# The gated second bias of the experts: from two TensorE products to eight VectorE operations

## The chip, the cores and the metric

The kernel runs on all eight cores of one Trainium2 chip. Each core takes one image of the batch and runs the same program; no core talks to another. The metric is the device time in microseconds of the slowest core. A profile shows one execution, taken on its slowest core. Its span runs from the first to the last instruction of that core.

## The reference, cut to what matters

The whole network is a chain of four blocks on 256 tokens of 96 channels per core: a Fourier filter with an MLP, a convolution block, attention with a binarised feed-forward, and attention with a mixture of four experts. The change touches only the last feed-forward. Its input is the normalised `t`, and its result is added to `t`, which is then the output of the kernel.

```python
def _L3_ffn_ref(x, gate_w, gate_b, w1, b1, w2, b2):
    scores = jnp.einsum('bsd,de->bse', x, gate_w) + gate_b
    probs = jax.nn.softmax(scores, axis=-1)
    topk_vals, topk_idx = jax.lax.top_k(probs, TOP_K)
    mask = jnp.sum(jax.nn.one_hot(topk_idx, NUM_EXPERTS, dtype=probs.dtype), axis=-2)
    masked = probs * mask
    masked = masked / (jnp.sum(masked, axis=-1, keepdims=True) + 1e-09)
    h = jax.nn.gelu(jnp.einsum('bsd,edh->ebsh', x, w1) + b1[:, None, None, :], approximate=False)
    y = jnp.einsum('ebsh,ehd->ebsd', h, w2) + b2[:, None, None, :]
    out = jnp.einsum('bse,ebsd->bsd', masked, y)
    return out
...
    t = t + _L3_ffn_ref(_ln_t(t), ...)
```

With gates g(s, e), the sum over experts of g(s, e) b2(e, d) is the part that the change computes in another way: it is 256 tokens x 96 channels, out of four gates per token and four bias rows.

## The kernel before, in words

The program is written engine by engine. Each engine has one list of instructions in the order of the code, and semaphores hold one engine back for another (`wait_ge`, `then_inc`). There is no planner and there are no loops on the chip; all Python loops are unrolled.

The residual stream `X` lies in SBUF as two halves of 128 tokens, 96 channels each. All weights come in packs by one queue of SyncE (L308 to L317), in the order in which they are used; the pack `l3`, for the last block, is the last. It holds among others the weights of the experts and the second bias, `e_b2`, as four rows of 96 numbers, one expert on each partition 0 to 3. After the loads SyncE waits for the final sums and stores each half of `X` (L319 to L322).

**The experts on TensorE (L665 to L716).** After the last normalisation is turned (`turn(MO)`), the gate scores and the first expert's up products are computed by halves (`gate_or_up`). Then for each expert `e` TensorE issues the up products of expert `e + 1` (`expert_up`, L682: three of 256 tokens), and the down products of expert `e` (`expert_down`, L691: for each half of the tokens three products that accumulate in one PSUM bank, six in all). Each fp32 product is two weight loads and two matmuls in the profile, so an up group shows x6 and a down group x12. Two further pieces stand in this list: `turn_gates` (L698) ahead of expert 1's down products, which transposes the gates of both halves so that the expert index lies on partitions, and `gate_bias` (L705) behind expert 2's down products, which multiplies the turned gates (4 x 128) with the four bias rows (4 x 96) for each half.

**ScalarE (L851 to L858)** applies Gelu with the first bias to the twelve up results, one instruction each, and copies the turned gates from PSUM to SBUF behind the seventh of them.

**VectorE (L1166 to L1215)** computes the gates in small operations (twelve counted steps), then adds for each expert and half the down product times the gate to `X` (L1207, `scalar_tensor_tensor`: (PSUM x gate) + X). An add of expert `e` waits for its down products and for the add of expert `e - 1` to the same half. Behind expert 2 it adds the bias product for both halves at once (L1213).

**Banks.** The down products of experts `e` and `e + 2` use the same two PSUM banks, so `expert_down(e)` waits from expert 2 on for the adds of expert `e - 2` (L687). The functions that the diff touches:

Of the kernel before, what the change touches and what calls it, by code (L numbers as in the profile page):

```python
# [17 lines left out]
ALU = mybir.AluOpType  # L18
ACT = mybir.ActivationFunctionType
# [3 lines left out]
HH, WW, C = 16, 16, 96  # L23
P = 128
TOK = HH * WW
HALVES = TOK // P
HID = 4 * C
HT = HID // P
# [39 lines left out]
NE = 4  # L68
GATE_STEPS = 12
GATE_EPS = 1e-9  # L70
LN_EPS = 1e-5


# [8 lines left out]
UP_XS, UP_L0, UP_CONV, UP_L1, UP_A2, UP_F2, UP_A3 = range(1, 8)  # L82
# [13 lines left out]
           "b_out": C, "n2_g": 1, "n2_b": 1, "w1": HID, "b1": HT, "w2": HT * C, "b2": C},  # L96
    "l2": {"w_qkv": QKV_W, "w_proj": C, "qw1": HID, "qw2": HT * C, "qb1": HT, "qb2": C, "top": 1, "low": 1},
    "l3": {"w_qkv": QKV_W, "w_proj": C, "b_proj": C, "gate_w": NE, "gate_b": NE, "rank": 2 * NE * NE,
           "e_b1": NE * HT, "e_b2": C, "e_w1": NE * HID, "e_w2": NE * HT * C},
}  # L100
WROWS = C + NB
TAP_ROWS = 9
# [13 lines left out]
def build_program(nc):  # L116
# [6 lines left out]
    with ctx:  # L123
        def sb(name, shape, dt=F32):
            return ctx.enter_context(nc.sbuf_tensor(name, shape, dt))

        def sem(name):
            return ctx.enter_context(nc.semaphore(name))

        psum = ctx.enter_context(nc.psum_tensor("psum", [P, 8, 512], F32))  # L130


        X = sb("X", [P, HALVES, C])
        pack = {n: sb(f"pack_{n}_sb", [PACK_ROWS[n], spots(w)[1]]) for n, w in PACKS.items()}

        def part(n, name, rows=P):
            lo, hi = spots(PACKS[n])[0][name]
            return pack[n][0:rows, lo:hi]
# [16 lines left out]
        e_w1 = part("l3", "e_w1", C).rearrange("p (e h) -> p e h", e=NE)  # L155
        e_w2 = part("l3", "e_w2").rearrange("p (e k c) -> p e k c", e=NE, k=HT)
        e_b1 = part("l3", "e_b1").rearrange("p (e k) -> p e k", e=NE)
# [3 lines left out]
        ident = ident_sb[:, :]  # L161
# [37 lines left out]
        score, gate_exp = sb("score", [P, HALVES, NE]), sb("gate_exp", [P, HALVES, NE])  # L199
        gate1, gate_all, euler = sb("gate1", [P, HALVES]), sb("gate_all", [P, HALVES]), sb("euler", [P, HALVES, NE])  # L200
        cmp_a, cmp_b = sb("cmp_a", [P, HALVES, NE * NE]), sb("cmp_b", [P, HALVES, NE * NE])
        gates, gates_t = sb("gates", [P, HALVES, NE]), sb("gates_t", [NE, TOK])
        warm = sb("warm", [P, WARM], BF16)
        idle = sb("idle", [P, 2])

# [22 lines left out]
        x_updated, bias_added = sem("x_updated"), sem("bias_added")  # L228
# [24 lines left out]
        qdown_filled, qy2_ready, qbounds, qunit_ready = sem("qdown_filled"), sem("qy2_ready"), sem("qbounds"), sem("qunit_ready")  # L253

        gate_filled, gate_step, gate_exp_ready = sem("gate_filled"), sem("gate_step"), sem("gate_exp_ready")
        gates_t_filled, gates_turned, gate_bias_filled = sem("gates_t_filled"), sem("gates_turned"), sem("gate_bias_filled")
        eup_filled, ehidden_ready, edown_filled = sem("eup_filled"), sem("ehidden_ready"), sem("edown_filled")
        e_added = sem("e_added")

        half = lambda t, n=P: slice(P * t, P * t + n)  # L260

# [14 lines left out]
        EUP_BANKS, GATE_BANK = 3, 7  # L276
# [48 lines left out]
        def _(pe):  # L325
            mm = nc.tensor.matmul
# [64 lines left out]
            for ri in (0, 1):  # L391
                for h in range(HALVES):
                    ins = mm(psum[0:C, DFT_BANK + ri, 0:POS], normed[:, h, :], dft[:, h, POS * ri:POS * ri + POS],
                             start=(h == 0), stop=(h == HALVES - 1))
# [75 lines left out]
            for t in range(HALVES):  # L470
                for k in range(PG):
                    ins = mm(psum[:, IDFT_BANK + t, 0:C], idft[:, k, half(t)],
                             filtered[:, k, :, :].rearrange("p n o -> p (n o)"), start=(k == 0), stop=(k == PG - 1))
# [7 lines left out]
            for n, name in enumerate(("on_g", "on_b")):  # L481
                for k in range(2):
                    ins = mm(psum[:, SUMS_BANK, C * n:C * n + C],
                             part("l1", name, C)[:, k:k + 1].broadcast_to([C, P]), w_out[:, k, :],
                             start=(k == 0), stop=(k == 1))
# [4 lines left out]
            for n, k in enumerate(PIECE_ORDER):  # L490
                pe.wait_ge(pieces_ready, n + 1)
                for dy in range(3):
                    ins = mm(psum[:, PIECE_BANKS[k], 0:INNER], pieces[:, k, dy:dy + HH, :].rearrange("p y x -> p (y x)"),  # L493
                             tap_w[:, k, dy, :], start=(dy == 0), stop=(dy == 2))
# [3 lines left out]
            for h in range(HALVES):  # L498
                pe.wait_ge(local_ready, h + 1)
                for t in range(HALVES):  # L500
                    ins = mm(psum[:, MIX_BANK + t, 0:INNER], mix[:, h, half(t)], local[:, h, :],
                             start=(h == 0), stop=(h == HALVES - 1))
# [3 lines left out]
            for k in range(2):  # L506
                for h in range(HALVES):
                    ins = mm(psum[0:C, RAW_BANK + k, 0:TOK], local[:, h, C * k:C * k + C], mix[:, h, :],
                             start=(h == 0), stop=(h == HALVES - 1))
# [6 lines left out]
            for t in range(HALVES):  # L516
                for k in range(2):
                    pe.wait_ge(raw_copied, k + 1)
                    ins = mm(psum[:, WOUT_BANK + t, 0:C], mixed_t[:, k, half(t)], scaled_out[:, k, :],
                             start=(k == 0), stop=(k == 1))  # L520
# [113 lines left out]
            for k in range(HT):  # L634
                mm(psum[:, QUP_BANKS[k], 0:TOK], ident, part("l2", "qb1")[:, k:k + 1].broadcast_to([P, TOK]),
                   start=True, stop=False)
# [14 lines left out]
            for k in range(HT):  # L651
                for t in range(HALVES):
                    pe.wait_ge(qh_ready, t + 1 if k == 0 else k + HALVES)
                    ins = mm(psum[:, QDOWN_BANK + t, 0:C], qh[:, k, half(t)], sign2[:, k, :], start=False, stop=(k == HT - 1))
# [37 lines left out]
                                 start=(k == 0), stop=(k == HT - 1))  # L692
                    ins.then_inc(edown_filled, 1)

            def turn_gates():
                pe.wait_ge(gate_step, GATE_STEPS)
                for t in range(HALVES):
                    ins = nc.tensor.transpose(psum[0:NE, GATE_BANK, half(t)], gates[:, t, :], ident)  # L698
                ins.then_inc(gates_t_filled, 1)

            def gate_bias():

                pe.wait_ge(gates_turned, 1)
                for t in range(HALVES):
                    ins = mm(psum[:, GATE_BANK, C * t:C * t + C], gates_t[:, half(t)], part("l3", "e_b2", NE),  # L705
                             start=True, stop=True)
                ins.then_inc(gate_bias_filled, 1)

            for e in range(NE):
                if e + 1 < NE:  # L710
                    expert_up(e + 1)
                if e == 1:
                    turn_gates()
                expert_down(e)
                if e == 2:
                    gate_bias()  # L716

        @block_ctx.scalar
        def _(act):
# [131 lines left out]
            for n in range(NE * HT):  # L851
                e, k = divmod(n, HT)
                act.wait_ge(eup_filled, n + 1)
                nc.scalar.activation(hidden[:, e, k, :], psum[:, n % EUP_BANKS, 0:TOK], ACT.Gelu,  # L854
                                     bias=e_b1[:, e, k:k + 1]).then_inc(ehidden_ready, 1)
                if n == 2 * HT:
                    act.wait_ge(gates_t_filled, 1)
                    nc.scalar.activation(gates_t[:, :], psum[0:NE, GATE_BANK, 0:TOK], ACT.Copy).then_inc(gates_turned, 1)  # L858

        @block_ctx.vector  # L860
        def _(dve):
# [201 lines left out]
            for k in range(HT):  # L1063
                ins = nc.vector.tensor_tensor(by_group(centred2[:, k, 0:QG * G2]), by_group(qw2[:, k, 0:QG * G2]),
                                              qmean[:, 1, :].unsqueeze(2).broadcast_to([P, QG, G2]), ALU.subtract)
# [61 lines left out]
            for k in range(HT):  # L1127
                dve.wait_ge(qup_filled, k + 1)
                ins = nc.vector.tensor_reduce(qpart[:, k:k + 1], psum[:, QUP_BANKS[k], 0:TOK], AX.X, ALU.max,
                                              apply_absolute_value=True)  # L1130
# [66 lines left out]
            gate(nc.vector.tensor_reduce(gate1[:, :], gates[:, :, :], AX.X, ALU.add))  # L1197
            gate(nc.vector.scalar_tensor_tensor(gate1[:, :], gate_all[:, :], GATE_EPS, gate1[:, :], ALU.mult, ALU.add))
            gate(nc.vector.reciprocal(gate1[:, :], gate1[:, :]))
            gate(nc.vector.tensor_tensor(gates[:, :, :], gates[:, :, :], spread_e, ALU.mult))  # L1200
            assert steps[0] == GATE_STEPS
            for e in range(NE):
                for t in range(HALVES):
                    dve.wait_ge(edown_filled, HALVES * e + t + 1)
                    if e:
                        dve.wait_ge(e_added, HALVES * (e - 1) + t + 1)
                    nc.vector.scalar_tensor_tensor(X[:, t, :], psum[:, edown_bank(e, t), 0:C],  # L1207
                                                   gates[:, t, e:e + 1], X[:, t, :], ALU.mult, ALU.add
                                                   ).then_inc(e_added, 1)
                if e == 2:  # L1210
                    dve.wait_ge(gate_bias_filled, 1)
                    dve.wait_ge(e_added, HALVES * (e + 1))
                    nc.vector.tensor_tensor(X[:, :, :], psum[:, GATE_BANK, 0:HALVES * C].rearrange("p (t c) -> p t c", t=HALVES),  # L1213
                                            X[:, :, :], ALU.add).then_inc(x_updated, 1)
                    dve.wait_ge(x_updated, HALVES * UP_A3 + 1)  # L1215

        @block_ctx.gpsimd
        def _(pool):
# [18 lines left out]
            nc.gpsimd.memset(stats[:, :, :, 6:8], 0.0).then_inc(eps_tuples, 1)  # L1237
            nc.gpsimd.memset(stats[:, :, :, 8:9], LN_EPS * C).then_inc(eps_tuples, 1)
            pool.wait_ge(eps_tuples, 2)
            nc.gpsimd.memset(stats[:, L1M, :, 8:9], LN_EPS * INNER).then_inc(eps_tuples, 1)  # L1240
            nc.gpsimd.memset(ones[:, :], 1.0).then_inc(ones_ready, 1)
# [175 lines left out]
```

## Time and profile before

| what | value |
|---|---|
| time, median of 3 runs | 99.54 us (99.54, 99.54, 100.17) |
| the profiled execution | 99.74 us |
| its span (core 7, the slowest; the others 97.3 to 97.8) | 98.0 us |
| TensorE busy in the span | 87.2 us (89%) |
| VectorE busy | 58.5 us (60%) |
| ScalarE busy | 41.1 us (42%) |
| GpSimd busy | 27.0 us (28%) |
| DMA | 6.27 MB |

The busy shares are averages over stages that differ much. The stretch of the experts is about the last 14 us of the span, and it must be read by itself: which engine works there without a gap, and which instruction the last store waits for.

### The profile page before, as it was taken

The numbers are of one execution on the slowest core, as the hardware profiler recorded it, in microseconds if no ns is written. First come the engines' busy times: TensorE is split into PE (matmuls) and PEld (weight loads), VectorE is DVE, ScalarE is ACT, GpSimd is POOL, SyncE is SP. The second block draws the span as 40 slices with busy tenths as digits, with TensorE's granted clock in tenths as the row PEclk, the third lists the DMA queues.
The fourth block names the chain that finished last, engine by engine and source line by source line (L and its number), as shares of the span: only waits on it lengthen the run. The fifth ranks groups of instructions, "written<-read, shape, count | busy, mean of one in ns | idle before, by whom it ended". The sixth has DMA issues, their size and how long they took to land.

```text
span 98.0 us, 1741 instructions; the slowest of 8 cores (97.3 to 98.0 us)
## 1 busy us (share of the span) xinstructions
PE 87.2 (89%) x621; PEld 61.6 (63%) x621; DVE 58.5 (60%) x202; ACT 41.1 (42%) x123; POOL 27.0 (28%) x58
## 2 busy tenths in 40 slices
PE   5939999999899997999979889799997988999990
PEld 2338464687589875947546656453663643998990
DVE  3419794585655487473994457757479637652141
ACT  4226154033420111863795710750349962456500
POOL 7404799341930353040010030004200204240000
PEclk9995899999999999999999999999999999999999
DMA  1799999983000000000000000000000000000001
GB/s 43 107 272 247 269 390 386 328 281 155 0 3 0 7 0 0 3 0 0 0 0 10 0 0 0 0 0 0 0 0 7 0 0 3 0 0 0 7 0 40
DMA packets 2052, 6.27 MB, mean 64 GB/s; under 512 B 490, under 2 KB 755, under 8 KB 1915
## 3 DMA queue, kind: packets, MB, share of 16 engines
q1 hardware_dynamic: 2025, 6.15, 20.9%
q8 instruction: 5, 0.08, 0.3%
q14 instruction: 4, 0.03, 0.1%
q10 hardware_dynamic: 18, 0.01, 0.0%
HBM read 6.05 MB, written 0.10 MB: 63 GB/s over the span
## 4 chain that ended last, share of the span: by engine, by line
PE 61%; DVE 13%; ACT 11%; DMA 5%; POOL 3%; issue 3%; SPq 0%; POOLq 0%; DVEq 0%
ACT probs L826 10%; PE psum L691 6%; DMA pack_dft_sb<-pack_dft 5%; PE psum L331 4%; PE psum L682 4%; PE psum L493 4%; PE psum L374 3%; POOL rstd L1223 3%; PE psum L578 3%; PE psum L543 3%; DVE normed L880 3%; PE psum L341 3%; PE psum L382 3%; DVE stats L869 2%; PE psum L559 2%
## 5 line engine op out<-in xcount | busy, mean ns | idle before, releaser
L1223 POOL TENSOR_TENSOR rstd<-moments,exponent 128x1 f32<-128x1 f32 x18 | 9.9, 564 | 34.5 <-DVE moments L872 29.0
L331 PE MATMUL psum<-warm 128*64 128x512 bf16 x58 | 17.3, 423 | 1.0 <-POOL warm L1233 1.0
L826 ACT ACTIVATE probs<-psum,nmax 128x128 f32<-128x128 f32 (+1 forms) x24 | 9.7, 444 | 2.6 <-DVE nmax L1081 2.6
L331 PEld LDWEIGHTS psum<-warm 128*64 128x64 bf16 x58 | 6.0, 120 | 7.6 <-issue 3.1
L569 PE MATMUL psum<-ident,probs 128*128 128x128 f32 x36 | 6.6, 291 | 1.6 <-ACT probs L826 1.2
L1081 DVE TENSOR_REDUCE nmax<-psum 128x1 f32<-128x128 f32 (+1 forms) x24 | 6.5, 346 | 1.2 <-PE psum L559 1.2
L737 ACT ACT_TABLE_LOAD x5 | 6.4, 1283 | 1.4 <-PEq L1412 1.4
L854 ACT ACTIVATE hidden<-psum,pack_l_sb 128x256 f32<-128x256 f32 x12 | 5.2, 471 | 3.5 <-PE psum L682 2.0
L569 PEld LDWEIGHTS psum<-ident,probs 128*128 128x128 f32 x36 | 3.7, 140 | 4.4 <-ACT probs L826 4.0
L341 PE MATMUL psum<-ident,normed 128*96 128x128 f32 x14 | 4.3, 310 | 1.9 <-DVE normed L880 1.6
L691 PE MATMUL psum<-pack_l_sb,hidden 128*128 128x96 f32 x48 | 6.0, 275 | 0.0
L691 PEld LDWEIGHTS psum<-pack_l_sb,hidden 128*128 128x128 f32 x48 | 5.8, 192 | 0.2
L1303 POOL COPY rec_wide<-rec 128x128 f32<-128x128 f32 (+1 forms) x4 | 1.1, 264 | 17.0 <-DVE rec L1094 17.0
L1257 POOL TENSOR_TENSOR by_im<-pack_w_sb,spectrum_im 96x576 f32<-96x576 f32 (+1 forms) x4 | 5.0, 1259 | 2.5 <-ACT spectrum_im L760 2.0
L341 PEld LDWEIGHTS psum<-ident,normed 128*96 128x96 f32 x14 | 1.7, 124 | 6.2 <-DVE normed L880 6.2
L1088 DVE COPY probs_t<-psum 128x384 f32<-128x384 f32 x10 | 5.1, 540 | 0.9 <-PE psum L569 0.9
L826 ACT ACTIVATION_READ_ACCUMULATOR probs<-psum,nmax 128x1 f32 x24 | 5.5, 230 | 0.0
L1207 DVE SCALAR_TENSOR_TENSOR X<-psum,gates,X 128x96 f32<-128x96 f32 x8 | 2.4, 316 | 5.1 <-PE psum L691 5.0
L869 DVE BATCH_NORM_STATS2 stats<-psum 128x6 f32<-128x96 f32 x10 | 2.5, 254 | 4.2 <-PE psum L382 2.5
L682 PE MATMUL psum<-normed_t,pack_l_sb 96*128 96x256 f32 x18 | 4.5, 388 | 0.0
L945 DVE TENSOR_TENSOR by_re<-pack_w_sb,psum 104x576 f32<-104x576 f32 (+1 forms) x5 | 4.2, 869 | 0.5 <-DMA pack_w_sb<-pack_w 0.5
L493 PE MATMUL psum<-tap_w,pieces 97*128 97x192 f32 x24 | 4.2, 330 | 0.0
(195 smaller groups left out, 174.1 us busy)
## 6 DMA issues: line engine op xcount, KB each, us to landing
pack_l_sb<-pack_l SPq DMA_DIRECT2D x1, 1754.0 KB, 17.7
pack_l_sb<-pack_l SPq DMA_DIRECT2D x1, 789.5 KB, 11.6
pack_w_sb<-pack_w SPq DMA_DIRECT2D x3, 234.0 KB
pack_l_sb<-pack_l SPq DMA_DIRECT2D x1, 674.5 KB, 13.4
pack_w_sb<-pack_w SPq DMA_DIRECT2D x1, 468.0 KB
pack_l_sb<-pack_l SPq DMA_DIRECT2D x1, 385.0 KB, 9.0
pack_m_sb<-pack_m SPq DMA_DIRECT2D x1, 337.5 KB, 9.7
pack_dft_sb<-pack_dft SPq DMA_DIRECT2D x1, 295.0 KB, 5.3
```

The lines of the kernel that those rows point to most:

```text
L331: mm(psum[0:WARM, bank, :], warm[:, :], warm[:, :].unsqueeze(1).broadcast_to([P, 512 // WARM, WARM]), start=True, stop=True)
L341: nc.tensor.transpose(psum[0:C, turn_banks[l][t], 0:P], normed[:, t, :], ident).then_inc(turn_filled, 1)
L493: ins = mm(psum[:, PIECE_BANKS[k], 0:INNER], pieces[:, k, dy:dy + HH, :].rearrange("p y x -> p (y x)"), tap_w[:, k, dy, :], start=(dy == 0 ...
L569: ins = nc.tensor.transpose(psum[:, PROBS_TURN[h], half(n)], probs[:, h, half(n)], ident)
L682: mm(psum[:, n % EUP_BANKS, 0:TOK], e_w1[:, e, half(k)], normed_t[:, :], start=True, stop=True).then_inc(eup_filled, 1)
L691: ins = mm(psum[:, edown_bank(e, t), 0:C], hidden[:, e, k, half(t)], e_w2[:, e, k, :], start=(k == 0), stop=(k == HT - 1))
L737: nc.scalar.activation(idle[:, 1:2], idle[:, 0:1], f)
L826: ins = nc.scalar.activation(probs[:, h, cols], psum[:, SCORE_BANKS[h], cols], ACT.Exp, bias=nmax[:, t, h:h + 1], accum_out=prob_sums[:, t ...
L854: nc.scalar.activation(hidden[:, e, k, :], psum[:, n % EUP_BANKS, 0:TOK], ACT.Gelu, bias=e_b1[:, e, k:k + 1]).then_inc(ehidden_ready, 1)
L1081: ins = nc.vector.tensor_reduce(nmax[:, t, h:h + 1], psum[:, SCORE_BANKS[h], cols], AX.X, ALU.max, negate=True)
L1088: nc.vector.tensor_copy(probs_t[:, h, :], psum[:, PROBS_TURN[h], 0:BLOCKS]).then_inc(probs_dve, 1)
L1223: nc.gpsimd.tensor_tensor(rstd[:, l, t:t + 1], moments[:, l, t, 1:2], exponent[:, t:t + 1], ALU.pow).then_inc(rstd_ready, 1)
```

## The change

The turn of the gates, its copy on ScalarE and the two bias products are dropped, with their three semaphores and the buffer `gates_t`. The four bias rows are laid out on all 128 partitions in the pack (`e_b2` grows from 96 to 384 columns, so each partition has all four rows). VectorE adds gate x bias row to `X` by a `scalar_tensor_tensor` with all its operands in SBUF, for each expert and half: those of experts 0 and 1 behind expert 0's sums, that of expert 2 behind expert 1's, that of expert 3 behind expert 2's. Each add of expert `e` now waits for the last bias step before it on the same half, and each bias step waits for the step ahead of it on its half. The single add of 192 columns (L1213) goes.

```diff
+BIASES_BEHIND = {0: (0, 1), 1: (2,), 2: (3,)}
...
-           "e_b1": NE * HT, "e_b2": C, "e_w1": NE * HID, "e_w2": NE * HT * C},
+           "e_b1": NE * HT, "e_b2": NE * C, "e_w1": NE * HID, "e_w2": NE * HT * C},
...
-            def turn_gates():
-                pe.wait_ge(gate_step, GATE_STEPS)
-                for t in range(HALVES):
-                    ins = nc.tensor.transpose(psum[0:NE, GATE_BANK, half(t)], gates[:, t, :], ident)
-                ins.then_inc(gates_t_filled, 1)
-
-            def gate_bias():
-
-                pe.wait_ge(gates_turned, 1)
-                for t in range(HALVES):
-                    ins = mm(psum[:, GATE_BANK, C * t:C * t + C], gates_t[:, half(t)], part("l3", "e_b2", NE),
-                             start=True, stop=True)
-                ins.then_inc(gate_bias_filled, 1)
-
             for e in range(NE):
                 if e + 1 < NE:
                     expert_up(e + 1)
-                if e == 1:
-                    turn_gates()
                 expert_down(e)
-                if e == 2:
-                    gate_bias()
...
-                if n == 2 * HT:
-                    act.wait_ge(gates_t_filled, 1)
-                    nc.scalar.activation(gates_t[:, :], psum[0:NE, GATE_BANK, 0:TOK], ACT.Copy).then_inc(gates_turned, 1)
...
+            e_b2 = part("l3", "e_b2").rearrange("p (e c) -> p e c", e=NE)
             for e in range(NE):
                 for t in range(HALVES):
                     dve.wait_ge(edown_filled, HALVES * e + t + 1)
                     if e:
-                        dve.wait_ge(e_added, HALVES * (e - 1) + t + 1)
+                        dve.wait_ge(e_bias_added, HALVES * BIASES_BEHIND[e - 1][-1] + t + 1)
                     nc.vector.scalar_tensor_tensor(X[:, t, :], psum[:, edown_bank(e, t), 0:C],
                                                    gates[:, t, e:e + 1], X[:, t, :], ALU.mult, ALU.add
                                                    ).then_inc(e_added, 1)
-                if e == 2:
-                    dve.wait_ge(gate_bias_filled, 1)
-                    dve.wait_ge(e_added, HALVES * (e + 1))
-                    nc.vector.tensor_tensor(X[:, :, :], psum[:, GATE_BANK, 0:HALVES * C].rearrange("p (t c) -> p t c", t=HALVES),
-                                            X[:, :, :], ALU.add).then_inc(x_updated, 1)
-                    dve.wait_ge(x_updated, HALVES * UP_A3 + 1)
+                for b in BIASES_BEHIND.get(e, ()):
+                    for t in range(HALVES):
+                        dve.wait_ge(e_added, HALVES * e + t + 1)
+                        if b != BIASES_BEHIND[e][0]:
+                            dve.wait_ge(e_bias_added, HALVES * (b - 1) + t + 1)
+                        nc.vector.scalar_tensor_tensor(X[:, t, :], e_b2[:, b, :], gates[:, t, b:b + 1], X[:, t, :],
+                                                       ALU.mult, ALU.add).then_inc(e_bias_added, 1)
...
-                    "e_b1": ..., "e_b2": a["L3_ffn_b2"],
+                    "e_b1": ..., "e_b2": rows(a["L3_ffn_b2"]),
```

`rows` lays a row out on all 128 partitions. On the host nothing is computed by it.

## Rows read from the trace of the kernel before

**Rows 1.** The page: span, and busy time, share and instructions of each engine.
```profile
span 98.0 us, 1741 instructions; the slowest of 8 cores (97.3 to 98.0 us)
...
PE 87.2 (89%) x621; PEld 61.6 (63%) x621; DVE 58.5 (60%) x202; ACT 41.1 (42%) x123; POOL 27.0 (28%) x58
```

**Rows 2.** The chain that ended last, its end: start us, us, what.
```profile
93.59 0.61 PE psum L705 x4
94.20 1.52 PE psum L691 x12
...
95.75 0.32 DVE X L1207
```

**Rows 3.** Timeline of PE matmuls: start us, us, engine, line, op, out<-in, xcount.
```profile
87.93 1.49 PE L682 MATMUL psum<-normed_t,pack_l_sb 96*128 96x256 f32 x6
89.26 0.38 PE L698 MATMUL psum<-ident,gates 128*4 128x128 f32 x2
89.48 1.48 PE L691 MATMUL psum<-pack_l_sb,hidden 128*128 128x96 f32 x12
90.79 1.49 PE L682 MATMUL psum<-normed_t,pack_l_sb 96*128 96x256 f32 x6
92.11 1.48 PE L691 MATMUL psum<-pack_l_sb,hidden 128*128 128x96 f32 x12
93.52 0.68 PE L705 MATMUL psum<-pack_l_sb,gates_t 4*128 4x96 f32 x4
94.13 1.58 PE L691 MATMUL psum<-pack_l_sb,hidden 128*128 128x96 f32 x12
```

**Rows 4.** Seven and one of the down matmuls, from shorter windows of that timeline.
```profile
92.65 0.94 PE L691 MATMUL psum<-pack_l_sb,hidden 128*128 128x96 f32 x7
...
93.32 0.28 PE L691 MATMUL psum<-pack_l_sb,hidden 128*128 128x96 f32 x1
```

**Rows 5.** Timeline of VectorE's sums and of the first store's issue.
```profile
87.94 0.32 DVE L1207 SCALAR_TENSOR_TENSOR X<-psum,gates,X 128x96 f32<-128x96 f32 x1
88.17 0.31 DVE L1207 SCALAR_TENSOR_TENSOR X<-psum,gates,X 128x96 f32<-128x96 f32 x1
90.32 0.32 DVE L1207 SCALAR_TENSOR_TENSOR X<-psum,gates,X 128x96 f32<-128x96 f32 x1 [1.84 <-PE psum L691]
93.63 0.32 DVE L1207 SCALAR_TENSOR_TENSOR X<-psum,gates,X 128x96 f32<-128x96 f32 x1 [0.35 <-PE psum L691]
95.13 0.32 DVE L1207 SCALAR_TENSOR_TENSOR X<-psum,gates,X 128x96 f32<-128x96 f32 x1 [0.54 <-PE psum L691]
95.48 0.35 SPq L321 DMA_DIRECT2D out_x<-X  x1
```

**Rows 6.** One window: us, PE, PEld, DVE, ACT, POOL busy, PEclk, DMA share, GB/s.
```profile
86.78:95.72 8.94, 8.93 (x67) 8.13 (x65) 3.38 (x14) 3.42 (x9) 0.00 (x0) 1.00 0.01 2
```

**Rows 7.** VectorE groups by form: busy us, mean ns of one, idle before, its releaser.
```profile
L1158 DVE SCALAR_TENSOR_TENSOR X<-qy,pack_l_sb,X 128x96 f32<-128x96 f32 x2 | 0.6, 297 | 0.0
...
L1213 DVE TENSOR_TENSOR X<-psum,X 128x192 f32<-128x192 f32 x1 | 0.4, 357 | 0.3 <-PE psum L705 0.3
```

**Rows 8.** Timeline of ScalarE: the copy of the gates, and the last three Gelus.
```profile
89.68 0.37 ACT L858 ACTIVATE gates_t<-psum 4x256 f32<-4x256 f32 x1 [0.61 <-PE psum L698]
...
91.45 1.34 ACT L854 ACTIVATE hidden<-psum,pack_l_sb 128x256 f32<-128x256 f32 x3 [0.68 <-PE psum L682]
```

**Rows 9.** The last load's issue, DMA in a window (as rows 6), its first user.
```profile
pack_l_sb<-pack_l SPq DMA_DIRECT2D x1, 1754.0 KB, 17.7
...
24.00:25.00 1.00, 1.00 (x5) 0.33 (x3) 0.96 (x6) 0.00 (x0) 0.86 (x2) 1.00 0.03 14
...
L1284 POOL TENSOR_SCALAR pack_l_sb<-pack_l_sb x2: 537/580/623, 25.9 to 34.5; 96x128 f32<-96x128 f32 x2
```

**Rows 10.** Timeline of GpSimd and VectorE where both multiply or add from SBUF.
```profile
15.59 1.42 POOL L1263 TENSOR_TENSOR tap_w<-tap_w,pack_in_sb 97x576 f32<-97x576 f32 x1
...
16.30 0.92 DVE L976 TENSOR_TENSOR X<-X,pack_in_sb 128x192 f32<-128x192 f32 x1
```

More of the change, by code:

```diff
@@ L201, in build_program @@
         cmp_a, cmp_b = sb("cmp_a", [P, HALVES, NE * NE]), sb("cmp_b", [P, HALVES, NE * NE])
-        gates, gates_t = sb("gates", [P, HALVES, NE]), sb("gates_t", [NE, TOK])
+        gates = sb("gates", [P, HALVES, NE])
         warm = sb("warm", [P, WARM], BF16)
@@ L255, in build_program @@
         gate_filled, gate_step, gate_exp_ready = sem("gate_filled"), sem("gate_step"), sem("gate_exp_ready")
-        gates_t_filled, gates_turned, gate_bias_filled = sem("gates_t_filled"), sem("gates_turned"), sem("gate_bias_filled")
         eup_filled, ehidden_ready, edown_filled = sem("eup_filled"), sem("ehidden_ready"), sem("edown_filled")
-        e_added = sem("e_added")
+        e_added, e_bias_added = sem("e_added"), sem("e_bias_added")
         half = lambda t, n=P: slice(P * t, P * t + n)
@@ L1399 @@
                     "b_proj": rows(a["L3_attn_b_proj"]), "gate_w": a["L3_ffn_gate_w"], "gate_b": rows(a["L3_ffn_gate_b"]),
-                    "e_b1": a["L3_ffn_b1"].reshape(NE, HT, P).transpose(2, 0, 1).reshape(P, -1), "e_b2": a["L3_ffn_b2"],
+                    "e_b1": a["L3_ffn_b1"].reshape(NE, HT, P).transpose(2, 0, 1).reshape(P, -1), "e_b2": rows(a["L3_ffn_b2"]),
                     "e_w1": a["L3_ffn_w1"].transpose(1, 0, 2).reshape(C, -1),
```

## The prediction, made blind

> **What bounds the kernel now.** The page comes first: TensorE is busy for 89% of the span, VectorE for 60% [rows 1]. These shares say nothing of one stage, so the second view is the chain of waits, at its end. There stand TensorE's expert groups, one behind the other, and at the very end the add of the last half at 95.75 us [rows 2]. The two bias products stand in that chain with 0.61 us, and the group behind them with 1.52. The third view is one window over the experts: in 8.94 us TensorE is busy for 8.93, VectorE for 3.38, ScalarE for 3.42, GpSimd not at all, and the granted clock is 1.00, which is the 2.4 GHz level [rows 6]. So until 95.71, the end of the last matmul group [rows 3], each microsecond that leaves TensorE's list can move the end, as long as VectorE, with 5.6 us idle there, keeps up. The step between last matmul and last add is 0.04 us, the add takes 0.32, then comes the store.
>
> **TensorE: the turn of the gates.** It stands between an up and a down group. With it, the down group starts 89.48 - 87.93 = 1.55 us after the start of the up group; the next pair, without a turn, has 92.11 - 90.79 = 1.32 [rows 3]. The difference, 0.23, is two matmuls at the pace of 0.11 each; I take 0.22. Every later instruction of TensorE starts that much earlier.
>
> **TensorE: the bias products.** Down matmuls follow each other at (0.94 - 0.28) / 6 = 0.11 us from start to start, by differences of the unrounded rows 0.1115 [rows 4]. Expert 2's last one starts at 93.32. Without anything between, expert 3's twelve follow at this pace: the last starts at 93.32 + 12 x 0.1115 = 94.66 and ends at 94.93. Now it ends at 94.13 + 1.58 = 95.71 [rows 3]. That is 0.78. Four matmuls at the pace are only 0.45; the rest is at the borders. The last down matmul and the first bias matmul start 93.52 - 93.32 = 0.20 apart, and expert 3's group takes 1.58 where expert 2's took 1.48 [rows 3, 4]. So matmuls of 4 rows next to matmuls of 128 rows cost a gap at each change. In the transition from 96 rows to 128 (90.79 to 92.11) no such gap shows. The Trainium skill, page "TensorEngine Tiling (Array Packing)", section Key Properties, says that changing the tiling mode drains TensorE; by that rule too the gaps belong to the products and go with them. Sum on TensorE: 0.22 + 0.78 = **1.00 us**.
>
> **ScalarE.** The copy of the turned gates (0.37 us) goes [rows 8]. I cost it at nothing either way: what hides it is that TensorE never waits for a hidden tile here (8.93 of 8.94 busy, rows 6). The last Gelu ends at 91.45 + 1.34 = 92.79; it moves with its up product to 92.57. Expert 3's first down matmul moves to 93.43 - 0.22 = 93.21, and it needs the third tile only four matmuls later, at 93.65, so 1.08 us stay. Without this cover each later Gelu would cost TensorE its lateness in full.
>
> **VectorE: eight steps more, one less.** No operation of exactly this kind is in the trace. The nearest row is the same operation at the same size with all tensors in SBUF, 0.297 us [rows 7]; with PSUM as one source it takes 0.32. I take 0.32. Two such adds with nothing to wait for start 0.23 apart [rows 5]. From below the bound is that spacing, 0.23; from above it is the row of a two-source operation from SBUF that took 0.92 us for 192 columns where the form with a PSUM source takes 0.36, 2.6 times as much [rows 7, 10]. That gives 2.6 x 0.297 = 0.77 a step. I take the low end because GpSimd was multiplying from SBUF from 15.59 to 17.01 and is idle in the experts' window [rows 6, 10].
>
> Place by place, with 0.04 us from a waited result to the next start:
> - Behind expert 0. Its adds start at 87.94 and 88.17, end at 88.48. Four steps in two dependent pairs, each pair 0.32 + 0.04 plus a staggered partner, are over by about 89.4. Expert 1's first add then comes at 90.32 - 0.22 = 90.10 [rows 5]. 0.7 spare.
> - Behind expert 1, two steps in a gap of about 1.6 us. Spare.
> - Behind expert 2, the tight place. Its second add moves from 93.63 to 93.41 and ends at 93.73. Bias step half 0 starts at 93.64 (it waits only for the first add), half 1 at 93.88, ending at 94.20. Expert 3's first add is released at 95.13 - 1.00 = 94.13 or a little before, and starts there. Its second needs the bias of its half (94.20) and the down product: 94.93 + 0.04 - 0.22 = 94.75. So 0.55 us spare, on the add that counts.
>
> The dropped add of 192 columns (0.36 at 94.24) was not on the chain. SyncE has nothing behind its waits but the two stores: the first is issued 0.35 us after the first add's result [rows 5] and would be off the queue at 94.85; the second add is done at 94.75 + 0.32 = 95.07. Both stores move along.
>
> **The load.** The pack grows by 288 columns x 128 rows x 4 bytes = 147 KB, 8% of its 1754 KB. It is last in the queue; DMA share is 0.03 from 24 to 25 us, so it has landed by 24 us, and its first user, the second of the two scalings by GpSimd, starts at 34.5 [rows 9]. Some 0.4 us more of DMA end inside 10 us of cover. I cost it at nothing. Without that cover, the 0.4 would stand ahead of GpSimd's scaling.
>
> **Sum.** The profiled execution took 99.74: a span of 98.0 and 1.7 around it. It becomes 98.74. The median of the runs is 0.20 lower, 99.54, so the forecast is **98.54 us**.
>
> **Rivals.**
> 1. *The gaps stay.* If the 0.17 at the two changes of row count belong to something else, say the wait for expert 1's adds ahead of expert 3 (L687), only 0.83 goes: 98.71. Against it: the same wait ahead of expert 2's group (92.11) shows no gap, and the gap is on both sides of the bias products. 5%.
> 2. *VectorE works strictly one after the other.* If an operation began only when the one before it had ended, each step would be 0.32 + 0.04: from 93.73 the two bias steps and expert 3's first add end at 94.81, the last add starts at 94.85 instead of 94.75. Gain 0.90, time 98.64. Against it stand two adds of this very form that start 0.23 apart though each takes 0.32 [rows 5]. 4%. The Trainium skill, page "VectorE: DVE Perf Modes", section The DRAIN you can't avoid, has this as its rule: the next operation waits until the pipe is empty.
> 3. *VectorE becomes the bound, and it ends slower.* Place: the bias steps, price 0.77 + 0.04 each, if reading three operands from SBUF is slow of itself and not through GpSimd. Four behind expert 0 last from 88.48 to 91.72, expert 1's adds to 92.31, two steps to 93.93, expert 2's adds to 94.52, two steps to 96.14, the last add ends at 96.73. It ended at 96.07 before, so 100.2. It begins to cost from 0.37 a step (the tight place), and eats the whole gain at 0.73. For it: rows 10. Against it: the 0.297 of rows 7. 4%.
> 4. *Something upstream of 86 us moves* by the longer load or another placing of the code, a few tenths either way. Nothing in the profile points to it. 9%.
>
> **How the numbers follow.** The forecast has 78%. About 1% is what a measurement of this kernel can tell from no change, and 1% of 99.54 is 98.54: the forecast lies on that line. Of the three runs before two stand at 99.54 and one at 100.17, so a new median before is rather higher than lower; I give 45 of the 78 to faster, 33 to within 1%. Rivals 1 and 2 lie within. Rival 3 is split between within and slower, 2 and 2. Rival 4: 4 faster, 3 within, 2 slower. Faster 0.49, within 0.47, slower 0.04. The range: the forecast with the spread of a median of some 0.3 us to each side gives 98.2 to 98.9, rivals 1 and 2 lie inside, and half of the cases of rival 4 ask for up to 99.1. Rival 3 stays outside.
>
> **What would show it.** In the chain after: no L698 and L705, expert 3's down group right behind expert 2's with 1.34 us for the twelve, and its group time at 1.3 to 1.5, not 1.58. VectorE's bias steps at 0.28 to 0.32, and the last add released by TensorE, not by a bias step. The span of the last stretch, from expert 0's first down product to the end, shorter by 1.00. Wrong would be: bias steps of over 0.37 us, idle time of TensorE ahead of a down group, or a last add that waits for VectorE itself.

## The result, and the profile after

The changed kernel takes **98.71 us** (median of 8 runs, 98.62 to 100.43); the kernel before, run beside it on the same chips, 99.69 us (8 runs, 99.46 to 100.23). The ratio is 0.9892, 95% interval [0.9869, 0.9915]; ratios, here and below, leave out the disturbed executions, which took over 1.5% longer than the fastest of the same kernel (here the one of 100.43). Forecast were 98.54 and a gain of 1.00. The medians differ by 0.98 us, the ratio says 1.08 us with 0.23 to each side.

The page of the changed kernel, its head (as in [rows 1]):

```profile
span 97.0 us, 1736 instructions; the slowest of 8 cores (96.2 to 97.0 us)
...
PE 86.4 (89%) x615; PEld 60.4 (62%) x615; DVE 60.2 (62%) x209; ACT 40.7 (42%) x122; POOL 27.0 (28%) x58
```

TensorE has 0.8 us less busy time, VectorE 1.7 more: seven instructions more, and not one of them in the chain of waits, whose end is this (as [rows 2]; start us, us, what):

```profile
90.69 1.32 PE psum L682 x6
92.02 2.67 PE psum L691 x24
94.69 0.02 issue
94.71 0.32 DVE X L1187
```

The two down groups of experts 2 and 3 have grown together: 24 matmuls in 2.67 us, 0.111 each. Before, expert 2's group stood there with 1.31, the bias products with 0.61 and expert 3's group with 1.52 [rows 2], 3.44 in all. Line 1187 is the add that was line 1207 [rows 5]. Two lines of the kernel before, expert 2's group in the chain and expert 0's in the timeline, are these:

```profile
92.28 1.31 PE psum L691 x12
...
86.62 1.48 PE L691 MATMUL psum<-pack_l_sb,hidden 128*128 128x96 f32 x12
```

The timeline of the changed kernel, TensorE, VectorE and the store (start us, us, engine, line, operation; in brackets the idle time before it and what ended it):

```profile
86.58 1.48 PE L691 MATMUL psum<-pack_l_sb,hidden 128*128 128x96 f32 x12
...
91.86 2.82 PE L691 MATMUL psum<-pack_l_sb,hidden 128*128 128x96 f32 x24
...
93.37 0.32 DVE L1187 SCALAR_TENSOR_TENSOR X<-psum,gates,X 128x96 f32<-128x96 f32 x1 [0.35 <-PE psum L691]
93.60 0.54 DVE L1195 SCALAR_TENSOR_TENSOR X<-pack_l_sb,gates,X 128x96 f32<-128x96 f32 x2
94.06 0.31 DVE L1187 SCALAR_TENSOR_TENSOR X<-psum,gates,X 128x96 f32<-128x96 f32 x1
94.40 1.00 SPq L321 DMA_DIRECT2D out_x<-X  x2
94.71 0.32 DVE L1187 SCALAR_TENSOR_TENSOR X<-psum,gates,X 128x96 f32<-128x96 f32 x1 [0.34 <-PE psum L691]
```

Here is the measure that all experiments below use: the **last stretch**, from the start of expert 0's first down matmul to the start of the last add. It is read inside one trace, so what happened before it on that core does not enter. Now it is 94.71 - 86.58 = 8.13 us. In the kernel before it was 95.75 - 86.62 = 9.13. The difference is 1.00. All eight cores of each trace agree on it: 9.12 to 9.13 before, 8.12 to 8.13 now. Upstream nothing moved beyond what the cores differ by among themselves: the stretch starts between 85.93 and 86.62 on the eight cores before, between 85.87 and 86.58 now. The two steps behind expert 2 (93.60, two in 0.54 us) and expert 3's first add (94.06) follow each other without a pause. Then VectorE is idle for 0.34 us until TensorE releases the last add. VectorE was late for the first half and in time for the second, which is the one that counts. Late means little here: the first add starts 7.48 us into the stretch, and 7.46 in the run without any bias below.

### The profile page after: what moved, and what is told of

It is laid out like the page before. It is cut to its first block, busy times and chain, and to the rows that moved or that the text cites. A ratio compares the mean times of both kernels' runs of the same rounds, so it can differ in the third digit from the quotient of the medians.

```text
span 97.0 us, 1736 instructions; the slowest of 8 cores (96.2 to 97.0 us)
## 1 busy us (share of the span) xinstructions
PE 86.4 (89%) x615; PEld 60.4 (62%) x615; DVE 60.2 (62%) x209; ACT 40.7 (42%) x122; POOL 27.0 (28%) x58
## 4 chain that ended last, share of the span: by engine, by line
PE 55%; DVE 15%; ACT 11%; DMA 9%; POOL 3%; issue 3%; SPq 2%; POOLq 0%; DVEq 0%
ACT probs L808 10%; DMA pack_w_sb<-pack_w 9%; PE psum L691 5%; PE psum L682 4%; PE psum L493 4%; PE psum L374 3%; POOL rstd L1204 3%; PE psum L578 3%; PE psum L543 3%; DVE normed L859 3%; PE psum L341 3%; PE psum L382 3%; PE psum L331 3%; DVE stats L848 2%; PE psum L559 2%
```

## The experiments

The theory: the whole gain is TensorE's list, 0.22 us for the turn and 0.78 for the bias products, of which 0.33 are the gaps at the change of row count; VectorE's steps and the larger load are free. Its rivals: the steps cost something and TensorE's gain is larger than it seems, or the gaps belong to something else, or VectorE works strictly in turn, or reading from SBUF alone is slow.

### Both ways at once

```diff
 # the kernel before, with TensorE's turn and products and ScalarE's copy kept
+                for b in BIASES_BEHIND.get(e, ()):
+                    ...  # the eight steps of the change
-                if e == 2:
-                    ...  # the add of the products (192 columns)
```

> TensorE's turn and bias products and ScalarE's copy stay, and VectorE's eight steps are there too; the products' result is not added (that add of 192 columns is left out). Theory (VectorE's steps are free, the whole gain is TensorE's): the chain keeps the products with 0.61 us and expert 3's group with 1.52, and the time is that of the kernel before, 99.69 +- 0.3. From the first down matmul of expert 0 to the start of the last add 9.13 us, as before. Rival (the gain comes with the steps on VectorE, by the add that was dropped or by an earlier release): below 99.2. Rival (the steps cost something that the shorter list of TensorE hides): above 100.0, and the last add waits for a bias step.

Measured: ratio to the kernel before 1.000 [0.9978, 1.0023]; 99.90 us beside 99.89. Its chain:

```profile
92.34 1.31 PE psum L692 x12
93.66 0.61 PE psum L706 x4
94.27 1.52 PE psum L692 x12
95.79 0.03 issue
95.81 0.32 DVE X L1209
```

The same 0.61 and 1.52 as in [rows 2]. Its first down matmul starts at 86.69, so the last stretch is 9.12. Eight steps on VectorE in place of the add of 192 columns, with nothing taken from TensorE, cost nothing and bring nothing.

### No bias at all

```diff
-                if e == 1:
-                    turn_gates()
-                if e == 2:
-                    gate_bias()
... and the copy, the add of 192 columns; no steps, pack as before
```

> The second bias of the experts is left out altogether, with turn, copy, products and the add of 192 columns; no step takes its place, and the pack is as before. Theory: 1.00 us less than before, the same as the changed kernel within 0.2, since neither the eight steps nor 147 KB of load cost anything; first down matmul to last add 8.13 us. Rival (steps or load cost): faster than the changed kernel by more than 0.3.

Measured: ratio to the kernel before 0.9907 [0.9881, 0.9933]. The changed kernel had 0.9892 [0.9869, 0.9915], so leaving the work out altogether is no faster than doing it on VectorE. The timeline has TensorE's first down matmul and the last add at

```profile
86.89 1.48 PE L691 MATMUL psum<-pack_l_sb,hidden 128*128 128x96 f32 x12
...
95.02 0.32 DVE L1200 SCALAR_TENSOR_TENSOR X<-psum,gates,X 128x96 f32<-128x96 f32 x1 [0.35 <-PE psum L691]
```

8.13 us, to the hundredth that of the changed kernel. The two runs together settle the sign of each part: TensorE's part is all of the gain, VectorE's none of it.

### Only the larger load

```diff
-           "e_b1": NE * HT, "e_b2": C, ...
+           "e_b1": NE * HT, "e_b2": NE * C, ...   # padded; the products read the first 96 columns
```

> Only the pack grows by 147 KB, as in the change; all work is that of the kernel before. Theory: the time of before, 99.69 +- 0.3; the load ends some 0.4 us later, 10 us ahead of its first use. Rival (the longer load moves something upstream): 0.2 to 0.4 slower, with the difference ahead of the first expert's products.

Measured: ratio 0.9993 [0.9972, 1.0014], last stretch 96.10 - 86.97 = 9.13. The window from 24 to 25 us (columns as in [rows 6]) has a DMA share of 0.07 with 30 GB/s, where core 7 of the kernel before had 0.03 with 14 [rows 9]:

```profile
24.00:25.00 1.00, 1.00 (x7) 0.59 (x7) 0.93 (x6) 0.00 (x0) 0.45 (x1) 1.00 0.07 30
```

This is core 4, and the window does not show the 147 KB by itself: on cores 0 and 4 of the kernel before nothing moved in it. From issue to landing the pack took 17.1 to 18.4 us over the eight cores, where it took 16.7 to 17.7 before; the medians are 0.2 apart. From 25 to 34 us no core of either kernel moves more than 3 GB/s, and the first user starts at 34.9 us in this trace. The load is free.

### Products of 128 rows in place of 4

```diff
-mm(psum[:, GATE_BANK, ...], gates_t[:, half(t)], part("l3", "e_b2", NE), ...)
+mm(psum[:, GATE_BANK, ...], hidden[:, 0, 0, half(t)], e_w2[:, 0, 0, :], ...)
```

> The bias products read 128 rows (a hidden tile and one of the weights) in place of 4 rows; their output has no meaning, so the bias is wrong. Nothing else changes. Theory (the gaps stand at the change of row count): four matmuls at 0.11 us, no gap on either side, so expert 3's last matmul comes 0.33 us sooner than before: first down matmul to last add 8.80 us instead of 9.13. Rival (the gaps belong to the place in the program, a wait ahead of the products or of expert 3): 9.13 stays.

Measured: ratio 0.9971 [0.9952, 0.9991], some 0.3 us less. The chain:

```profile
94.00 0.45 PE psum L705 x4
94.45 1.35 PE psum L691 x12
95.80 0.03 issue
95.83 0.32 DVE X L1207
```

And the start of the stretch, from the timeline:

```profile
87.03 1.48 PE L691 MATMUL psum<-pack_l_sb,hidden 128*128 128x96 f32 x12
```

0.45 for the four where it was 0.61, 1.35 for the group behind where it was 1.52. The last stretch is 95.83 - 87.03 = 8.80, as worked out. Same place, same waits, same count of matmuls: the 0.33 us were the two changes between 4 rows and 128. That the operands are other tiles does not explain it, for the next run reads 4 rows of the same hidden tile and keeps 0.61 and 1.52. Thirty-two times the rows made the group faster.

### Only the turn dropped

```diff
-                if e == 1:
-                    turn_gates()
... and its copy; the products read 4 rows of a hidden tile
```

> Only the turn of the gates and its copy are dropped; the bias products stay where they are, with 4 rows of a hidden tile in place of the turned gates, so the bias is wrong. Theory: 0.22 us less than before; first down matmul to last add 8.91 us. Rival (the turn also has a gap at its borders, or its copy holds up a Gelu that counts): more than 0.3 less.

Measured: ratio 0.9975 [0.9949, 1.0001]; the interval touches 1, and 0.22 us would be 0.9978. The trace is sharper (timeline, then the chain):

```profile
86.61 1.48 PE L691 MATMUL psum<-pack_l_sb,hidden 128*128 128x96 f32 x12
...
93.36 0.61 PE psum L704 x4
93.97 1.52 PE psum L691 x12
95.49 0.02 issue
95.52 0.32 DVE X L1201
```

The last stretch is 95.52 - 86.61 = 8.91, which is 0.22 less, while the chain keeps 0.61 and 1.52. The turn (4 columns of weights from 128 rows) has no gap at its borders. With the run above the sum is complete: 0.22 for the turn, 0.45 for four matmuls at the pace and 0.33 for the gaps are 1.00.

### All steps in the tightest place

```diff
-BIASES_BEHIND = {0: (0, 1), 1: (2,), 2: (3,)}
+BIASES_BEHIND = {2: (0, 1, 2, 3)}
```

> The changed kernel, with all eight bias steps behind expert 2's sums, in the place with the least room. Theory (steps start 0.23 us apart when what they need is there): eight steps from 93.60 on the clock of the changed kernel's trace, the last begins at 95.21, expert 3's adds at 95.44 and 95.68 instead of 94.06 and 94.71, so about 1.0 us slower than the changed kernel, level with the kernel before. Rival (an operation begins when the one before has ended, 0.36 a step): expert 3's last add at about 97.0, 2.3 us slower than the changed kernel.

Measured: ratio to the kernel before 1.0004 [0.9976, 1.0032], so the whole gain is gone, as worked out; the rival had asked for 1.3% above. The timeline of core 0:

```profile
86.16 1.48 PE L691 MATMUL psum<-pack_l_sb,hidden 128*128 128x96 f32 x12
...
93.18 1.92 DVE L1198 SCALAR_TENSOR_TENSOR X<-pack_l_sb,gates,X 128x96 f32<-128x96 f32 x8
95.01 0.54 DVE L1190 SCALAR_TENSOR_TENSOR X<-psum,gates,X 128x96 f32<-128x96 f32 x2
95.35 0.82 SPq L321 DMA_DIRECT2D out_x<-X  x2
```

Eight operations of 0.31 us in 1.92: they start (1.92 - 0.31) / 7 = 0.23 apart, though each waits for the one two before it. The last add starts at 95.23 (the chain of core 0 shows it there), 9.07 us into the stretch, and the other seven cores have 9.06 to 9.08. So a step costs 0.23 where VectorE is the bound, not the 0.36 of working strictly in turn. The Trainium skill, page "VectorE: DVE Perf Modes", section The DRAIN you can't avoid, states the stricter rule, that the next operation does not start until the pipe is empty, and adds that one that is not held starts earlier. Here the measurement decides, and it is 0.23 between starts for operations that last 0.31.

### GpSimd at work beside the experts

```diff
             nc.gpsimd.tensor_tensor(gate_exp[:, :, :], euler[:, :, :], score[:, :, :], ALU.pow)...
+            for n in range(6):
+                nc.gpsimd.tensor_tensor(busy[:, n, :], <qh, 512 columns>, <qh, 512 columns>, ALU.mult)
```

> The changed kernel; GpSimd, idle otherwise, multiplies two SBUF tensors of 128x512 six times into a buffer of its own, from 86.8 us on, beside the experts. Theory (the 0.92 us row was GpSimd's doing): the bias steps beside it take about 0.77 us in place of 0.32, the adds with a PSUM source stay at 0.32 or grow less, and the end comes 0.5 to 1.7 us later. Rival (that row was slow for another reason): steps at 0.32, time as the changed kernel.

Measured: 101.11 us (4 runs), ratio to the kernel before 1.0114 [1.0046, 1.0183]. By way of the kernel before that is 2.2% or 2.2 us slower than the changed kernel, with some 0.7 us to each side, where 0.5 to 1.7 were expected. The timeline shows another mechanism than a slower rate, GpSimd first, then VectorE:

```profile
87.20 1.27 POOL L1301 TENSOR_TENSOR busy<-qh 128x512 f32<-128x512 f32 x1
...
87.41 1.07 DVE L1176 SCALAR_TENSOR_TENSOR gates<-gates,gate_exp 128x8 f32<-128x8 f32 x1
...
92.09 1.28 POOL L1301 TENSOR_TENSOR busy<-qh 128x512 f32<-128x512 f32 x1
...
92.17 1.32 DVE L1196 SCALAR_TENSOR_TENSOR X<-pack_l_sb,gates,X 128x96 f32<-128x96 f32 x1
```

The first VectorE operation has eight elements and lasts 1.07 us; it ends at 88.48, just behind GpSimd's at 88.47. The bias step ends at 93.49, GpSimd's at 93.37. An operation of VectorE with two tensors in SBUF is held until the GpSimd operation under way ends, and its own size hardly matters. The adds with a PSUM source stay at 0.31 us. The small operations with one source that stand between the held ones are not held either, with GpSimd still at work: a reduction at 88.52 takes 0.16 us and a reciprocal at 89.73 takes 0.17, as in the changed kernel. Three of the small gate operations and three bias steps were held this way, and the delay reached TensorE, since expert 3's down products wait for expert 1's adds:

```profile
87.08 1.48 PE L692 MATMUL psum<-pack_l_sb,hidden 128*128 128x96 f32 x12
...
95.46 1.58 PE L692 MATMUL psum<-pack_l_sb,hidden 128*128 128x96 f32 x12 [1.63 <-DVE X L1188]
...
97.08 0.32 DVE X L1188
```

The last stretch is 97.08 - 87.08 = 10.00, which is 1.87 more than in the changed kernel. This is core 1, where the granted clock stayed at 1.00 up to the last matmuls. Three other cores of the same execution have 10.00 to 10.01. The remaining four have 10.40 to 11.02, and there the granted clock fell after TensorE's pause: on core 0 TensorE was idle for 1.64 us, and of the group behind it the larger part ran at 0.50, the 1.2 GHz level (timeline, then a window as in [rows 6]):

```profile
94.54 2.60 PE L692 MATMUL psum<-pack_l_sb,hidden 128*128 128x96 f32 x12 [1.64 <-DVE X L1188]
...
95.00:96.00 1.00, 1.00 (x7) 1.00 (x6) 0.95 (x5) 0.00 (x0) 0.00 (x0) 0.50 0.00 0
```

The same twelve matmuls took 1.58 on core 1. The pause is 1.63 to 1.65 on all eight cores, so by itself it does not tell which of them lose the clock. Both cores end level in this execution, with a span of 99.4 us: core 1 began the stretch late (87.08), core 0 began at 86.15 and lost 1.02 by the clock. So the hold is worth 1.87 us on every core, the clock up to 1.0 more on some, and how much of the 2.2 between the medians is the clock's stays open.

Two shorter runs, one execution each, separate the hold from a factor. First 24 products of 128x128:

> As the run with six GpSimd products beside the experts, but 24 products of 128x128 in place of six of 128x512. Theory (an operation of VectorE with two SBUF sources is held until the GpSimd operation under way ends): each such operation, the gates' of 8 elements too, is held at most one short GpSimd operation, some 0.3 to 0.5 us, so most take 0.3 to 0.7 us where they took 1.0 to 1.3. Rival (it is slowed by a factor, 2.6 or more, whenever GpSimd works): 0.8 and more for the bias steps, and the operations of 8 elements slowed in the same ratio as in the other run, to 1.0.

```profile
L1301 POOL TENSOR_TENSOR busy<-qh 128x128 f32<-128x128 f32 x24 | 10.1, 456 | 0.0
L1196 DVE SCALAR_TENSOR_TENSOR X<-pack_l_sb,gates,X 128x96 f32<-128x96 f32 x8 | 3.4, 479 | 0.0
...
L1176 DVE SCALAR_TENSOR_TENSOR gates<-gates,gate_exp 128x8 f32<-128x8 f32 x1 | 0.3, 264 | 0.0
```

(groups by form: busy us, mean ns of one, idle before). Operations of GpSimd of 0.46 us: the steps take 0.48 on average and 0.51 at most, the one of eight elements 0.26 where it took 1.07, and the two other gate operations 0.18 where they took 0.98 and 1.00. A factor would have kept them slow. This execution took 98.78 us, and its last stretch is 8.13, as in the changed kernel. Then six copies:

> The changed kernel with six GpSimd copies of 128x512 (one SBUF source) beside the experts. Theory (GpSimd holds VectorE's operations with two SBUF sources whatever it reads): the same 1.0 to 1.3 us, cut to the length of a copy. Rival (only a GpSimd operation with two sources holds them): steps at 0.31 us, and the end where the changed kernel has it.

```profile
L1301 POOL COPY busy<-qh 128x512 f32<-128x512 f32 x6 | 3.4, 616 | 0.0
L1196 DVE SCALAR_TENSOR_TENSOR X<-pack_l_sb,gates,X 128x96 f32<-128x96 f32 x8 | 2.8, 402 | 0.0
...
L1176 DVE SCALAR_TENSOR_TENSOR gates<-gates,gate_exp 128x8 f32<-128x8 f32 x1 | 0.4, 402 | 0.0
```

A copy reads one tensor and holds VectorE too: two of the eight steps, beside the last two copies, took up to 0.71 us (the median is 0.31, hence the mean of 0.40). The execution took 98.72 us and its last stretch is 8.13, so nothing is lost: the copies end by 90.1 us, ahead of the tight place. The Trainium skill, page "SBUF — State Buffer", section SBUF: two separate sides, says that GpSimd and a VectorE operation with two SBUF inputs share one pair of ports as an exclusive lock, held for the whole instruction. By that rule the length of GpSimd's instruction is the price for VectorE, and the three traces agree: the steps last up to 1.3, 0.5 and 0.7 us beside instructions of 1.27, 0.46 and 0.62. That a VectorE operation holds GpSimd in turn, no run here shows: the six products took 1.26 to 1.28 each.

## Why the prediction was right, point by point

- **TensorE's turn, 0.22.** Held: 8.91 against 9.13 with the turn alone taken out.
- **TensorE's products, 0.78, of it 0.33 at the borders.** Held: 8.91 with the turn alone taken out, 8.13 with the products gone too, and the run with 128 rows shows the 0.33 by itself. Rival 1 falls. Its price was too low: it put the two changes at 0.17 together, but by the prediction's own sum (0.78 less 0.45) they are 0.33, and about 0.17 is one of them. Had it come, 98.87 would have been the time and not 98.71, still inside the range.
- **ScalarE's copy, nothing.** No run isolated it; dropped together with the turn it left 0.22, all of which the turn accounts for.
- **The steps at 0.32, 0.55 us spare.** They took 0.31 and started 0.23 apart. The 0.55 is how long the last bias result lies ready; VectorE itself had less to spare, 0.34 us idle, since expert 3's first add stands between. The first add of expert 3 was put at 94.13 on the clock of before and came at 94.06 + 0.04 = 94.10, the last at 94.75 and came at 94.71 + 0.04. The kernel with both ways and the one without bias show the steps to be free from either side.
- **The load, nothing.** Held, ratio 0.9993. The row behind it was misread: 0.03 with 14 GB/s from 24 to 25 us means that bytes still moved on that core. By halves of the window it is 0.07 with 28 GB/s up to 24.5 and nothing behind, so the load had landed by 24.5, not by 24. With 10 us of cover this changes nothing.
- **Rival 2, strictly in turn.** Falls, by the eight steps in 1.92 us.
- **Rival 3, the price of 0.77.** It did not happen, and the reason given (GpSimd idle) agrees with the three runs with GpSimd at work, but the price was mis-sized because its mechanism was: a factor of 2.6 was read from one row of 0.92 us [rows 10]. What happens is a hold. In that row the other engine's operation ended at 17.01 and VectorE's at 17.22. Beside operations of 1.27 us a step costs up to 1.3 us, beside short ones 0.5, and the small gate operations, which the rival left out, pay as well. That is why the busy run's last stretch grew by 1.87 us where at most 1.7 were expected; on four cores came a lower clock behind TensorE's pause, which the expectation did not have either. What of the 2.2 is due to it is not shown.
- **Rival 4, something upstream.** Falls as far as the traces can tell: the stretch starts in the same band of 0.7 us over the cores before and after, and by the ratio the gain is 1.08 with 0.23 to each side, where the stretch alone gives 1.00.
- **The absolute time.** 98.54 was the old median of three less 1.00, with a range from 98.2 to 99.1, which holds the 98.71. The median of before over eight runs is 99.69, 0.15 higher, and 98.71 lies 0.17 above the forecast: the difference is that of the starting point. The gain, 0.98 by medians, stood on the line between within 1% and faster, as was said; the ratio puts it at 1.08%, and its interval holds both sides of the line.

## What to carry to other kernels

In a stretch where one engine is busy without a gap, the value of removing an instruction is its spacing in that engine's list plus the gaps at its borders, which stand in the difference between two like groups and not in its own duration: here 0.45 us of matmuls cost 0.78. Moving work to an engine with idle time is free only place by place; the same eight steps were free when spread over three gaps and took the whole gain back when put in one. Before giving VectorE operations with two SBUF sources, look at what GpSimd does at that time, and at how long its single instructions are. And a wait that comes to rest on TensorE can cost more than its length: behind a pause of 1.6 us four of eight cores ran on at the lower clock.

## What the runs showed of the hardware that was not expected

- A VectorE operation on 8 elements with two SBUF sources lasted 1.07 us beside a GpSimd product of 1.27; GpSimd's instructions were not slowed by it (1.26 to 1.28) and kept their spacing (1.22 to 1.25). A VectorE operation with a PSUM source next to it stayed at 0.31.
- Matmuls of 4 rows between matmuls of 128 rows cost 0.16 us more ahead and 0.17 more behind, in the chain, than matmuls of 128 rows do in the same place.
- Two stores whose sums come close together (0.22 apart) take 0.82 us to issue on SyncE's queue, where one takes 0.35: in the run with all steps late they begin 0.39 apart, and the second takes 0.43. There the second store was through some 0.25 us later than its add allowed; in the changed kernel the adds are 0.65 apart and it is not.
- Twelve fp32 matmuls of 128x128 by 96 columns took 1.58 us at a granted clock of 1.00 and 2.60 where most of them ran at 0.50, behind a pause of TensorE of the same 1.6 us.
